# Causal attention on one core: a 128-row second pass, value products in two halves, and the first group's operands loaded earlier

## The diff under test

1. The second pass contracts all 128 rows. GpSimd clears rows 64 to 127 of both QST and writes ones to rows 64 to 127 of both KST, and the matmuls of the second pass take the whole height. Rows 75 to 127 add ones times zero.
2. The value product of an item is cut in two at a multiple of 128 query columns. The first half stands between F1 and S1 of the next step, the second half where the whole stood. Of 512 columns each half has 256, of 384 the halves have 256 and 128, of 256 they have 128 each, and 128 columns stay whole in the first place.
3. `load_queries(0)` and `load_keys(0)` are issued when chunk 4 has been handed on (`c == CB`), behind a wait for the writes of chunks 0 to 3, and no longer behind all eight. The clearing is moved for it: QST[0] and QST[1] on GpSimd ahead of the norm, KST[0] right behind `tri_q`, KST[1] behind the last projection.

```diff
+                if c == CB:                       # SyncE, in the loop over chunks
+                    for p in range(2):
+                        sp.wait_ge(s[f"split_out{p}"], 16 * 6 * CB // 2)
+                    sp.wait_ge(s["ones_ready"], 3)
+                    load_queries(0)
...
-            sp.wait_ge(s["ones_ready"], 2)
+            sp.wait_ge(s["ones_ready"], 4)
...
-            load_queries(0)
             load_queries(1)
...
+            pool.wait_ge(s["powed"], G + 6)
+            pool.memset(QST[0][64:P, :], 0.0).then_inc(s["ones_ready"], 1)
+            pool.wait_ge(s["y_added"], G)
+            pool.memset(QST[1][64:P, :], 0.0).then_inc(s["ones_ready"], 1)
+            pool.wait_ge(s["ones_ready"], 1 + 1)
             norm_pool(pool, K_ATT)
...
+            pool.wait_ge(s["reduced"], G)
+            pool.memset(KST[0][64:TOP, :], 1.0).then_inc(s["ones_ready"], 1)
             pool.wait_ge(s["c_proj"], NC)
-            for p in range(2):
-                pool.memset(KST[p][64:96, :], 1.0).then_inc(s["ones_ready"], 1)
-            pool.wait_ge(s["ones_ready"], 2)
+            pool.memset(KST[1][64:TOP, :], 1.0).then_inc(s["ones_ready"], 1)
+            pool.wait_ge(s["ones_ready"], 4)
...
+                if c == CB:                       # ScalarE, in the loop over chunks
+                    for p in range(2):
+                        act.wait_ge(s[f"split_out{p}"], 16 * 6 * CB // 2)
+                    act.wait_ge(s["ones_ready"], 3)
+                    load_keys(0)
...
-            act.wait_ge(s["ones_ready"], 2)
-            load_keys(0)
+            act.wait_ge(s["ones_ready"], 4)
             load_keys(1)
...
-                    m = pe.matmul(banks[:, x * CH:x * CH + CH - r * P], KST[g % 2][0:KR + 3, h * SEQ + kt * P:h * SEQ + (kt + 1) * P],
-                                  QST[g % 2][0:KR + 3, h * SEQ + c * CH + r * P:h * SEQ + (c + 1) * CH], start=True, stop=True)
+                    m = pe.matmul(banks[:, x * CH:x * CH + CH - r * P], KST[g % 2][:, h * SEQ + kt * P:h * SEQ + (kt + 1) * P],
+                                  QST[g % 2][:, h * SEQ + c * CH + r * P:h * SEQ + (c + 1) * CH], start=True, stop=True)
...
-            def second_values(i):
+            def second_values(i, half):
...
+                mid = r * P + (CH - r * P + P) // (2 * P) * P
+                q0, q1 = ((r * P, mid), (mid, CH))[half]
+                last = half == 1 or mid == CH
+                if q0 == q1:
+                    return
                 for h in range(GH):
-                    m = pe.matmul(PB[4][32 * h:32 * h + 9, r * P:CH], VG[g % 2][:, h, kt, :], PTE[i % 3][:, h, 0:CH - r * P],
-                                  start=(kt == 0), stop=(kt == 4 * c + 3), skip_group_check=True)
-                m.then_inc(s["pv2"], 1)
+                    m = pe.matmul(PB[4][32 * h:32 * h + 9, q0:q1], VG[g % 2][:, h, kt, :], PTE[i % 3][:, h, q0 - r * P:q1 - r * P],
+                              start=(kt == 0 and half == 0), stop=(kt == 4 * c + 3), skip_group_check=True)
+                if last:
+                    m.then_inc(s["pv2"], 1)
...
                 if at < TOTAL:
                     first_pass(at, 1)
+                if 1 <= i <= TOTAL:
+                    second_values(i - 1, 0)
                 if 0 <= i < TOTAL:
                     second_scores(i, 1)
                 if at < TOTAL:
                     first_pass(at, 0)
                 if 1 <= i <= TOTAL:
-                    second_values(i - 1)
+                    second_values(i - 1, 1)
```

More of the change, by code:

```diff
@@ L121, in build_program @@
         PARTS = 3
+        TOP = P
         KR = PARTS * PARTS * HD
@@ L388, in _ @@
             sp.dma_start(wC[:, :, :], t["wC"]).then_inc(s["w1att_in"], 16)
[L390 to L396, removed]
-            for p in range(2):
-                sp.wait_ge(s[f"split_out{p}"], 16 * 6 * NC // 2)
-            sp.wait_ge(s["ones_ready"], 2)
             def load_queries(g):
@@ L409, in load_queries @@
                       .then_inc(s[f"stacks_in{p}"], 16)
+            for c in range(NC):
+                b, j = divmod(c, CB)
+                sp.wait_ge(s["c_low"], 2 * (c + 1))
+                for qk in range(2):
+                    for part in range(PARTS):
+                        sp.dma_start(scr[qk, b, :, part, :, j * CH:(j + 1) * CH], SPL[:, c % 2, qk, part, :])\
+                          .then_inc(s[f"split_out{c % 2}"], 16)
+                if c == CB:
[4 more added lines that the diff above has]
+            for p in range(2):
+                sp.wait_ge(s[f"split_out{p}"], 16 * 6 * NC // 2)
+            sp.wait_ge(s["ones_ready"], 4)
             def max_rows(cg):
@@ L696, in _, with load_keys @@
                 att_scalar(st)
+            def load_keys(g):
+                hg, p = divmod(g, 2)
+                if g >= 2:
+                    act.wait_ge(s["pv2"], (g - 1) * ITEMS)
+                for rep in range(PARTS):
+                    for r in range(PARTS):
+                        act.dma_start(KST[p][(rep * 3 + r) * 8:(rep * 3 + r + 1) * 8, :].rearrange("r (h n) -> r h n", h=GH),
+                                      scr[1, p, hg * GH:(hg + 1) * GH, rep].rearrange("h d n -> d h n"))\
+                           .then_inc(s[f"stacks_in{p}"], 16)
             norm_scalar(act, K_ATT, lambda c: chunk(XC, c))
```

## The computation

```
q = (x @ Wq.T).reshape(B, S, H, hd).transpose(0, 2, 1, 3)      # B=2, S=2048, H=16, hd=8
k, v likewise
scores = einsum('bhcd,bhsd->bhcs', qi, k) / sqrt(hd), masked to kpos <= qpos
p = softmax(scores); out = einsum('bhcs,bhsd->bhcd', p, v)
return out @ Wo.T
```

## Where the time went without the edit

| | |
|---|---|
| median of three executions | 5299.63 us (5291.7 to 5299.97) |
| the profiled execution, its own time | 5303.97 us |
| its span, on which all trace times are | 5301.7 us |
| mean granted TensorE clock in it | 0.967 |
| TensorE busy | 5004.0 us (94%) |
| VectorE, ScalarE, GpSimd busy | 3881.1, 3406.5, 2690.9 us |

### Its profile

One profiled execution on the slowest core, in us unless ns is written; L12 is line 12 of the kernel. 1 busy time (PEld: TensorE's weight loads), 2 busy tenths in 40 slices (PEclk: granted clock), 3 DMA queues, 4 the chain that ended last, 5 costly groups with the idle time before them and its releaser, 6 DMA issues.

```text
span 5301.7 us, 170646 instructions
## 1 busy us (share of the span) xinstructions
PE 5004.0 (94%) x74080; PEld 3241.8 (61%) x74080; DVE 3881.1 (73%) x5095; ACT 3406.5 (64%) x5293; POOL 2690.9 (51%) x1423
## 2 busy tenths in 40 slices
PE   8899999999999999999999999975999998989999
PEld 5577777777777777777777777762222222257776
DVE  5888888888888888888888888845666676533333
ACT  2588888888888888888888777742555555531111
POOL 2877777777777777777777777611111111110000
PEclk8899999999999999999999999986999999979999
DMA  2011111111111111111111111112111111000000
GB/s 73 24 40 46 34 30 43 45 31 33 38 47 35 31 33 55 31 34 33 44 41 35 30 46 37 34 43 53 19 19 19 19 19 19 1 37 4 4 4 4
DMA packets 97994, 167.93 MB, mean 32 GB/s; under 512 B 25081, under 2 KB 36866, under 8 KB 96898
## 3 DMA queue, kind: packets, MB, share of 16 engines
q1 hardware_dynamic: 94402, 147.99, 10.4%
q10 hardware_dynamic: 2880, 9.44, 1.2%
HBM read 47.37 MB, written 10.49 MB: 11 GB/s over the span
## 4 chain that ended last, share of the span: by engine, by line
DVE 29%; PE 28%; issue 20%; ACT 19%; POOL 1%; DMA 1%; SPq 1%; ACTq 0%; DVEq 0%; POOLq 0%
DVE TOK L951 8%; DVE ss L842 8%; PE D L1108 5%; PE D L1494 5%; PE D L1416 4%; ACT L625 4%; DVE rs L891 4%; DVE mx L912 4%; ACT hh L625 3%; ACT kTb L612 3%; ACT V L730 3%; PE D L1379 3%; PE D L1399 3%; ACT hh L730 2%; DVE mxp L983 1%
## 5 line engine op out<-in xcount | busy, mean ns | idle before, releaser
L468 POOL TENSOR_TENSOR rn<-ss,mhalf 128x33 f32<-128x33 f32 (+2 forms) x198 | 1095.7, 5534 | 332.6 <-DVE ss L844 315.4
L983 DVE TENSOR_REDUCE mxp<-D 128x2 f32<-128x1024 f32 (+3 forms) x640 | 672.2, 1064 | 308.4 <-PE D L1383 154.2
L472 POOL TENSOR_TENSOR hh<-hh,rr 128x1024 f32<-128x1024 f32 x192 | 365.4, 1903 | 469.7 <-DVE rr L896 469.7
L730 ACT ACTIVATE V<-D 128x1024 f32<-128x1024 f32 (+3 forms) x426 | 366.0, 896 | 275.5 <-PE D L1399 274.1
L951 DVE TENSOR_TENSOR TOK<-D,wA 128x1024 f32<-128x1024 f32 x384 | 466.1, 1214 | 0.0
L842 DVE TENSOR_REDUCE ss<-TOK 128x32 f32<-128x2048 f32 x192 | 437.0, 2276 | 0.0
L1315 PE MATMUL D<-PTb,V 64*64 64x32 f32 x24576 | 406.2, 220 | 8.4 <-issue 7.6
L1315 PEld LDWEIGHTS D<-PTb,V 64*64 64x64 f32 x24576 | 382.1, 135 | 34.3 <-issue 10.4
L891 DVE TENSOR_REDUCE rs<-hh 128x16 f32<-128x1024 f32 x192 | 234.2, 1220 | 204.4 <-ACT hh L625 204.4
L653 ACT ACTIVATE V<-D 128x512 f32<-128x512 f32 x384 | 229.6, 598 | 236.8 <-PE D L1283 171.9
L476 POOL TENSOR_TENSOR XC<-XC,TOK 128x1024 f32<-128x1024 f32 x128 | 303.1, 2368 | 49.7 <-DVE TOK L951 49.7
(11 more groups left out here) (238 smaller groups left out, 11646.2 us busy)
## 6 DMA issues: line engine op xcount, KB each, us to landing
V<-V SPq DMA_DIRECT2D x936, 64.0 KB, 2.0
V<-V SPq DMA_DIRECT2D x192, 192.0 KB, 2.5
RB<-watt_dram SPq DMA_DIRECT2D x12, 512.0 KB, 4.2
X<-watt_dram SPq DMA_DIRECT2D x12, 512.0 KB, 4.0
parts_dram<-hh SPq DMA_DIRECT2D x48, 128.0 KB, 2.4
RA<-parts_dram SPq DMA_DIRECT2D x12, 384.0 KB
TOK<-parts_dram ACTq DMA_DIRECT2D x36, 128.0 KB
X<-parts_dram SPq DMA_DIRECT2D x12, 384.0 KB
```

The lines of the kernel that those rows point to most:

```text
L468: pool.tensor_tensor(rn[:, st % 2, lo:hi], ss[:, st % 2, lo:hi], mhalf[:, lo:hi], ALU.pow).then_inc(s["powed"], 1)
L472: pool.tensor_tensor(sh, sh, rr[:, :].unsqueeze(2).to_broadcast([P, HEADS, 64]), ALU.mult).then_inc(s["pnorm"], 1)
L730: act.activation(PTE[i % 3][:, 2 * hp:2 * hp + 2, 0:CH - r * P], pair_of(("S", i + LAG, hp))[:, :].rearrange("p (h n) -> p h n", h=2)[:, : ...
L983: dve.tensor_reduce(mxp[:, 2 * hp:2 * hp + 2, qt, kc], pair_of(("F", at, hp))[:, :].rearrange("p (h n) -> p h n", h=2)[:, :, 0:keys], AX.X ...
```

## Forecast, written ahead of the run

TensorE was taken to bound the kernel, losing time to a step stall awaiting ScalarE, clock falls and a late start. Terms -42 - 20 - 14 = -76 us from 5299.6 gave 5224 us, range 5200 to 5260.

## Measured

The kernel now needs 1.1% less time.

The changed kernel takes **5242.06 us** (median of four executions, 5235.94 to 5248.51), the kernel before beside it 5299.8 us. The ratio is 0.9893, 95% interval 0.988 to 0.9905: 57.7 us faster, where 76 were forecast and the range was 5200 to 5260. Two kernels further down (the halves alone, and the change without its rows) spread over 3 and 4% between executions: their medians are of all executions, their ratios of the faster ones alone.

The account below looks back on a forecast made before the run.

Parts of the forecast that it names:

- The step of a full-width item: Causal attention, S0 to next S0: 3.30 us becomes 3.06, as the 0.46 us stall ahead of F0 goes.
- The last items: Some 18 items without a first pass beside them: period rises from 1.94 to 2.27 us, 6 us lost.
- The group: One group of the attention stage, 126.6 us before, was expected near 118 us.
- The sum of part 2: Value product in halves: 48 us gained in full items, 6 lost in the last steps, -42 us; ends -50 and -30.
- I count no gain for the 12 narrow items: Items near the diagonal, where the first half waits for exponentials and mask: taken as zero gain.
- a late mask would hold it up: S1 is queued behind the first half's wait for the previous item's mask; expected near the diagonal, no loss counted.
- Part 3: Early load at the start: first product at about 3608 instead of 3628, -20 us; ends -38 and 0.
- Part 1: Second pass over 128 rows: no extra matmul time, five of eight clock falls avoided, -14 us; ends 0 and -25.
- At most three or four stretches at 0.50 between the start and the last group: Sign for TensorE's granted clock in the attention stage, where the kernel before fell eight times.
- The load moves and the start doesn't: Rival, 12%: chunk 5's writes wait behind the loads, first product still near 3628; -56 us, 5244.
- The change doesn't do what it says: Rival, 4%: 64-row memsets take three times as long, delaying the norm and loads; 5239 us.
- The clock is deaf to rows: Rival, 25%: zero rows do not lift TensorE's clock, the eight falls stay; -62 us, 5238.

Follow-up runs that it names:

- both waits repaired: The change plus GpSimd's mask first, maxima turned an item sooner, value product whole in the last 21 items, next group's keys issued by SyncE: 5198.05 us, ratio 0.9809.

## Review

### Why the prediction was right, and where it was not

The forecast was too low by 18 us, and inside its range. By its steps:

- **The step of a full-width item** was right: 3.04 us for 3.06, no wait ahead of F0, the pieces of the sum as laid out. The last items (S0 to S0 over 21 of them) lost 5.8 us in the profile, for 6. The group was named as near 118 us and takes 121.2; that is where the next point shows.
- **The sum of part 2** was too high. With the rows in place the stage got 34.3 us shorter, of which the rows alone give 990.4 - 980.85 = 9.6, so the halves would have given 24.7 where 42 were forecast (a bookkeeping split, as the parts don't add up). The step that failed is "I count no gain for the 12 narrow items". It should have been a loss. The text had named the place ("a late mask would hold it up"), but took zero for its price. Items 3 and 4 took 5.66 to 5.93 us before and 6.4 to 9.1 after in the six groups that load keys, on average 1.96 us more with the fall that comes with it in every second group: 12 of the missing 17 us. The other 5 are not traced to a place. And the reason named was wrong: mask and splitting moved out of the way changed little (4 us of the stage, nothing in the medians), the key loads moved away from ScalarE gave 25 us (16 in the stage). In the kernel before these loads stood in the same place, where they cost a wait of 0.96 us.
- **Part 3** was right: -20.6 us by itself for -20, first product at 3603.9 for 3608, and held by chunk 7, as one of the two named. The way there was another: the text has chunk 7 wait for the writes of chunk 5 behind the loads, but the long wait is one earlier, chunk 6's 13.52 us for the writes of chunk 4, which were issued ahead of the loads. That the sum came within 4 us is partly luck.
- **Part 1** was right in its own size, -11.8 us alone for -14, and right against the reading that only busyness counts. "At most three or four stretches at 0.50 between the start and the last group" was wrong: six are left there. That the clock falls at all in these kernels is tied to the waits: with both waits repaired it doesn't fall once in 904 us.
- **What the whole working missed** is that the terms aren't independent. Part 2 was costed at a clock of 1.00 because the kernel before had 0.97. With 75 rows the interleaved halves bring a clock of 0.72 and 5563 us. The forecast's sum came out near because all three parts were made together. A change of part 2 alone would have been forecast at 5258, and missed by 305 us.

Three of the rivals gave numbers closer than the forecast, all for the wrong reason. *The load moves and the start doesn't* (12%) gave 5244, but the first product came 24.4 us earlier. *The change doesn't do what it says* (4%) gave 5239, but clearing 64 rows takes 6.92 us on GpSimd, as 32 rows did. *The clock is deaf to rows* (25%) gave 5238, but three kernels that differ only in rows take 5580, 5268 and 5242 us. The measured 5242 lay near this one since the falls stayed, and they stayed because of waits.

Left open: why one order of the same products holds the clock and another loses it, and whether chunk 7 could come earlier at the start (no kernel tried another place for the loads).

### What to carry to other kernels

Read the granted clock as a part of the step's cost, and look at it again after any change of order in TensorE's queue: a reordering that saves 0.26 us a step cost 263 us in total here, until the contraction was padded with zero rows, which cost nothing in the step. Where an engine waits for a semaphore, look at what the engine that raises it was doing just before, its DMA issues included: nine issues of 0.4 us on ScalarE cost 16 to 25 us of the kernel. And undo the parts of a change one by one before crediting any of them.

### What the runs showed that was not expected

- TensorE at 0.50 while its products follow one another for 221.90 of 221.90 us, in code that runs at 1.00 elsewhere in the same execution. The Trainium skill (TensorE: Matmul & The Clock Gate, What's actually happening) has the clock follow how busy the engine has been; here the trace does not agree. In these kernels the rows that the products contract decide too: 75, 96 and 128 rows give the stage a mean clock of 0.70, 0.95 and 0.97.
- The kernels with 75 rows and halves are also unsteady: 5407 to 5634 us for one of them, where the others stay within 16 us.
- The same sixteen products cost the clock nothing back to back (5300.5 us) and 263 us when eight of them stand 1.5 us earlier.
- Two waits of 1.1 to 1.9 us in a group, and 6 us at the end, were worth 44 us together, 0.8% of the kernel; the change itself took 5.4 us off a group, the repair of the two waits another 5.5 (121.2 to 115.7). A wait that a fall follows costs the fall too.
